# Choice of experts and placing of an image's rows behind the next image's score maxima, and waits for sent rows in thirds

## The chip, the cores and the metric

The kernel runs on one core of one Trainium2 chip. The metric is the device time of one execution in microseconds, the median of three runs. TensorE is called PE here, VectorE DVE, ScalarE ACT, GpSimd POOL and SyncE SP.

## What is computed

Eight images of 256 channels and 48 x 48 pixels go through a criss-cross attention and a mixture of experts:

```
x = x + gamma * (out_H + out_W)        # q, k, v of the normalised x; one softmax over a pixel's column and row (96 scores)
t = tokens(x)                          # 2304 tokens of 256 channels for each image
n = layernorm(t)
sel = sigmoid(n @ expert_sel.T)        # 32 experts
sel_val, sel_idx = top_k(sel, 2)       # two experts for each token
out = t + sum_e w[t, e] * relu(n @ keys[e]) @ values[e]
```

## The kernel before

Every engine has its own program, and semaphores tie them together. The first phase (up to 1218 us) walks over the images with `front(i)`; the second phase reads pages of 128 rows, each page of one expert, and applies that expert. Only the first phase is touched by the change.

`front(i)` for images 1 to 7 does the attention of image i and, between its steps, the gate of image i - 1; `front(0)` has no gate in it, and `back(7)` ends the last image. In the order in which PE goes through `front(i)`:

- the output projection of image i - 1, turns of both images, and the gate's logits of i - 1;
- six chunks of q and k: a matmul (L497), three ACT instructions that add the bias (L636 to L638), two of DVE (L894, L896), then the scores of the chunk's lines (`line_scores`, L487) and on DVE a copy by columns (`by_columns`, L883) and the maxima (`line_max`, L874);
- six groups of scores by columns with their maxima; the maxima are turned (L518, L521), DVE makes the negative maximum of each pixel (L919 to L924, `nm_ready`), and SP carries it through DRAM into two rows of QK (L279, L283, `nm_in`);
- the scores again with the maximum taken off (L534, here called the shifted scores), and ACT's exponentials;
- the values turned, `turn(o, n)` (L549) on PE and `keep(o, n)` on ACT; the softmax sums (L574, 96 matmuls that the profile shows as 192); `attend` (L561); DVE scales by the sums' reciprocal, which SP spreads over R (L290), and the next `front` begins.

The gate of image i - 1 stands in this as follows. DVE finds each token's eight largest gates (`choose_top`, L774) behind chunk 3, their indices (`choose_index`, L781) behind chunk 4, and the hits of the two chosen experts (`choose_hits`, L785 to L795) behind the last maximum by lines. PE ranks the hits (`rank`, L429 and L432, 28 matmuls) behind the turned maxima. DVE places the rows (`place`, L804 to L843) behind `nm_ready`: it reads the ranks out of banks 6 and 7 (`rank_used`, L806), writes the slot of each row (L832, `slot_ready`), and goes on with the owners of the pages. The sums go to bank 6, so PE waits for `rank_used` ahead of them. The scratch of choice and placing lies in Z, which `store_z` writes, so ACT waits for `slot_ready` ahead of it.

POOL waits for `slot_ready` and sends the rows of image i - 1 with 36 indirect DMAs (L339), each of 128 rows of `x2t`, and counts them on `row_sent`. `keep_tokens` in the next `front` writes the next image's rows to `x2t` on ACT (L624, nine copies) and waits ahead of the first for all rows sent.

Of the kernel before, what the change touches and what calls it, by code (L numbers as in the profile page):

```python
# [15 lines left out]
TOPK = 2  # L16
# [3 lines left out]
def build(nc, x, Wq, bq, Wk, bk, Wv, bv, gamma, expert_sel, keys, values, out):  # L20
    B, C, H, W = x.shape
    CQ = Wq.shape[0]
    E, _, HID = keys.shape
# [3 lines left out]
    NCH = H // ROWS  # L27
# [8 lines left out]
    TPB = NT // P  # L36
# [19 lines left out]
    with ExitStack() as ctx:  # L56
# [4 lines left out]
        def sem(name):  # L61
            return ctx.enter_context(nc.semaphore(name))
# [17 lines left out]
        R = sb("R", [P, NT])  # L80
# [38 lines left out]

        SG = sb("SG", [P, TPB, E])  # L120

        gate_at = Z[:, 0, :].rearrange("p (m t e) -> p m t e", t=TPB, e=E)
        OH = [gate_at[:, k] for k in range(TOPK)]
        hits = sb("hits", [P, TPB + 1, E], BF16)
        s_pos = gate_at[:, 2]
# [82 lines left out]
        tails_ready = sem("tails_ready")  # L208
        tails_set = sem("tails_set")
        prefilled = sem("prefilled")  # L210
        row_sent = sem("row_sent")
        owner_sum = sem("owner_sum")
        owner_ready = sem("owner_ready")
        pool_passed = sem("pool_passed")
# [13 lines left out]
        NCONST = 13  # L228
        VSTEPS = 3
        GSTEPS = 29  # L230
        SENT = 16 * TPB * TOPK
        FILLS = -(-NPAGE // UN)

        block = phase.enter_context(nc.Block())
# [13 lines left out]
        @block.sync  # L248
        def _(sp):
            sp.dma_start(X[0], x_d[0]).then_inc(x_loaded[0], 16)  # L250
            sp.dma_start(wq_raw, Wq).then_inc(w_loaded, 16)
            sp.dma_start(wk_raw, Wk).then_inc(w_loaded, 16)
            sp.dma_start(wv_raw, Wv.rearrange("(m p) c -> p m c", p=P)).then_inc(w_loaded, 16)
            sp.dma_start(es_raw, expert_sel).then_inc(w_loaded, 16)
            for k, bias in enumerate((bq, bq, bk)):
                sp.dma_start(bqk[k * CQ:(k + 1) * CQ, :], bias.rearrange("(p o) -> p o", o=1)).then_inc(w_loaded, 16)
            for m in range(CH):
                sp.dma_start(bvg[:, m:m + 1], bv[m * P:(m + 1) * P].rearrange("(p o) -> p o", o=1)).then_inc(w_loaded, 16)
            sp.dma_start(gam[:], gamma.rearrange("(o g) -> o g", o=1).broadcast_to([P, 1])).then_inc(w_loaded, 16)

            for k in range(2):
                sp.wait_ge(aug_ready, k + 1)
                for o in range(2):
                    sp.dma_start(QK[o][KQ:KX, k * NT:(k + 1) * NT].bitcast(F32), Z[0:4, 0, :]).then_inc(aug_placed, 16)
                sp.wait_ge(aug_placed, 32 * k + 32)

            def front(i, p, both):
                if not (isinstance(i, int) and i == B - 1):
                    if both:
                        sp.wait_ge(logits_ready, i * 3)  # L270
                        sp.sem_inc(sp_passed, 1)
                    nx = i + 1
                    d = x_d[bass.ds(nx, 1)].rearrange("o p c t -> (o p) c t")
                    sp.dma_start(X[1 - p], d).then_inc(x_loaded[1 - p], 16)

                sp.wait_ge(nm_ready, i + 1)
                sp.sem_inc(sp_passed, 1)
                for o in range(2):
                    sp.dma_start(nmax_d[o].rearrange("s (p j) -> p s j", j=L), NM[:, :, o, :]).then_inc(nm_out, 16)  # L279
                sp.wait_ge(nm_out, i * 32 + 32)  # L280
                sp.sem_inc(sp_passed, 1)
                for o in range(2):
                    sp.dma_start(QK[o][KM:KX, 0:NT].bitcast(F32), nmax_d[o]).then_inc(nm_in, 16)  # L283

                sp.wait_ge(rsum_ready, i + 1)
                sp.sem_inc(sp_passed, 1)
                sp.dma_start(rsum_d.rearrange("o (h w) -> (o h) w", h=H), SR[:]).then_inc(rsum_out, 16)
                sp.wait_ge(rsum_out, i * 16 + 16)
                sp.sem_inc(sp_passed, 1)
                sp.dma_start(R[:], rsum_d.broadcast_to([P, NT])).then_inc(rsum_in, 16)  # L290

            def back(i, p):
                pass

            images(sp, front, back)

        @block.gpsimd
        def _(pool):
# [31 lines left out]
            def send(i):  # L330

                pool.wait_ge(slot_ready, i + 1)
                pool.wait_ge(tails_ready, i + 1)
                if isinstance(i, int) and i == 0:
                    pool.wait_ge(prefilled, 16 * FILLS)
                pool.sem_inc(pool_passed, 1)
                for t in range(TPB):
                    for k in range(TOPK):
                        nc.gpsimd.indirect_dma_start(  # L339
                            out=slots_d, out_offset=bass.IndirectOffsetOnAxis(ap=slot[:, t, k:k + 1], axis=0),  # L340
                            in_=x2t[:, t, :], in_offset=None).then_inc(row_sent, 16)

            def front(i, p, both):
                pool.wait_ge(var_ready, i + 1)
# [10 lines left out]
                second(i)  # L355

            images(pool, front, back)
            pool.wait_ge(row_sent, B * SENT)


        stat_bank = [bank[b] for b in (0, 1, 6, 7)]
# [10 lines left out]
        def _(pe):  # L372
# [64 lines left out]
            def front(i, p, both):  # L437
# [83 lines left out]
                            last = nc.tensor.matmul(to[:, P + b * W + a:P + (b + 1) * W:2], ident[0:L, a * W + b:(a + 1) * W:2],  # L521
                                                    other[:], start=True, stop=True)
                last.then_inc(max_turned, 1)
                if both:
                    rank(i - 1)

                pe.wait_ge(nm_in, i * 32 + 32)
                for k in range(NJ):
# [36 lines left out]
                pe.wait_ge(xc_ready, i + 1)  # L565
                turn(0, 0)
                if both:

                    pe.wait_ge(rank_used, i)

                for o in range(2):
# [5 lines left out]
                for o in range(2):  # L577
                    if o == 1:
                        pe.wait_ge(z_col, i * NJ + NJ)
                        turn(1, 0)  # L580
                    for n in range(NCH):
                        if n + 1 < NCH:
                            turn(o, n + 1)
                        attend(o, n)
                        if o == 0 and n == 0:

                            pe.wait_ge(sums_kept, i + 1)
                            nc.tensor.transpose(bank[6][:, 0:P], SC[:], ident[:]).then_inc(sums_turned, 1)
# [14 lines left out]
        def _(act):  # L603
# [12 lines left out]
            def keep_tokens(i):  # L616

                if isinstance(i, int) and i == 0:
                    act.wait_ge(prefilled, 16 * FILLS)
                else:  # L620
                    act.wait_ge(row_sent, i * SENT)
                for k in range(HALF):
                    act.wait_ge(x2_turned, i * HALF + k + 1)
                    nc.scalar.activation(x2t[:, 2 * k:2 * k + 2, 0:C],  # L624
                                         stat_bank[(HALF + k) % 4][:].rearrange("p (t c) -> p t c", c=C),
                                         ACT.Copy, scale=0.5).then_inc(x2_kept, 1)

            def front(i, p, both):
# [42 lines left out]
                                       bank[k % 4][:, 0:CT].rearrange("p (w h) -> p w h", h=H)).then_inc(z_col, 1)  # L671

                keep(0, 0)
                if both:

                    act.wait_ge(slot_ready, i)
                act.wait_ge(sums_ready, i * 2 + 2)
                if both:
                    act.wait_ge(rsum_out, i * 16)
# [2 lines left out]
                for o in range(2):  # L682
                    if o == 1:
                        keep(1, 0)
                    for n in range(NCH):
                        if n + 1 < NCH:
                            keep(o, n + 1)
                        if o == 0:
                            store_z(n)
# [10 lines left out]
        def _(dve):  # L700
# [99 lines left out]
            def place(i, g):  # L800
# [27 lines left out]
                g.then(last)  # L828

                if not isinstance(i, int) or i > 0:  # L830
                    dve.wait_ge(row_sent, i * SENT)
                nc.vector.tensor_copy(slot[:], slotf[:]).then_inc(slot_ready, 1)  # L832

                g.then(tt(grow[0:E, 8, :], cum[0:E, :], ident[0:E, 0:E], ALU.mult))
# [14 lines left out]
            def front(i, p, both):  # L849
# [39 lines left out]
                for n in range(NCH):  # L889
                    cols = slice(n * CT, (n + 1) * CT)  # L890
                    kcols = slice(NT + n * CT, NT + (n + 1) * CT)
                    dve.wait_ge(qk_hi, i * NCH + n + 1)
                    b = bank[4 + n % 2]
                    stt(QK[1][2 * CQ:KQ, cols], b[0:CQ, 0:CT], bqk[0:CQ, 0:1], QK[1][0:CQ, cols].bitcast(F32),  # L894
                        ALU.add, ALU.subtract)
                    stt(QK[1][CQ:2 * CQ, kcols], b[2 * CQ:KQ, 0:CT], bqk[2 * CQ:KQ, 0:1], QK[1][2 * CQ:KQ, kcols].bitcast(F32),  # L896
                        ALU.add, ALU.subtract).then_inc(qk_ready, 1)
                    if n >= 1:
                        by_columns(n - 1)
                        line_max(n - 1)  # L900

                    if both and n == 1:
                        scale_logits(i - 1)
                    if both and n == 3:
                        choose_top(i - 1, g)
                    if both and n == 4:
                        choose_index(i - 1, g)
                by_columns(NCH - 1)
                for k in range(NCH - 1, NJ):
                    line_max(k)  # L910
                    if both and k == NCH - 1:
                        choose_hits(i - 1, g)
                dve.wait_ge(max_turned, i + 1)
                dve.wait_ge(maxed, i * NJ + NJ)
                if both:
# [7 lines left out]
                dve.wait_ge(nm_hi, i + 1)  # L923
                stt(NM[:, 1].bitcast(F32R), MX[:], -1.0, NM[:, 0], ALU.mult, ALU.subtract).then_inc(nm_ready, 1)  # L924
                if both:
                    place(i - 1, g)

                dve.wait_ge(sums_kept, i + 1)
# [346 lines left out]
```

## Time and profile before

| | |
|---|---|
| median of 3 runs | 1716.06 us (1715.91 to 1724.21) |
| the profiled execution | 1719.16 us, its span 1717.4 us |
| mean granted TensorE clock | 0.854 of 2.4 GHz |
| PE busy | 1284.7 us, 75% of the span |
| DVE busy | 874.9 us, 51% |
| ACT busy | 678.9 us, 40% |
| POOL busy | 660.1 us, 38% |

Busy shares are means over the whole span, and none of them is near 100%: what an image takes is set by chains of waits between engines. So the rows further down are of single stretches of an image. Times in rows count from the span's start. A row of a window gives the stretch, its length, busy us and instructions (x) of PE, of PE's weight loads, of DVE, ACT and POOL, and then PE's granted clock, the DMA share and GB/s. A clock of 1.00 is 2.4 GHz, 0.50 is 1.2 GHz; values between are stretches with some of each.

### The profile page before, as it was taken

Reading aid. Unit: us, or ns where it says so; the run is one execution under the profiler, and the core shown is the slowest. Engines: PE = TensorE matmul, PEld = TensorE weight load, DVE = VectorE, ACT = ScalarE, POOL = GpSimd, SP = SyncE. Lnnn points to the kernel's source line nnn. Section 1 sums busy time; section 2 is a strip of 40 time slices with the busy share of each in tenths; the row PEclk is TensorE's granted clock in tenths of the full one; section 3 lists DMA queues with packets and bytes.
Section 4 is the critical chain, followed back from the end, with each engine's and each line's share of the span. In section 5 each row is a group of like instructions: output and inputs, shape, how many; then the busy total and the mean of one; then the engine's idle time right before and its main releaser. Section 6 shows DMA issues by size and latency. Waiting matters only on the chain. (4 is left out here: it accounts for less than half of the span.)

```text
span 1717.4 us, 28595 instructions
## 1 busy us (share of the span) xinstructions
PE 1284.7 (75%) x9604; PEld 1103.4 (64%) x9605; DVE 874.9 (51%) x2544; ACT 678.9 (40%) x1619; POOL 660.1 (38%) x655
## 2 busy tenths in 40 slices
PE   3003996996996996996996996960299888888883
PEld 3002975974974975975975965850188777777772
DVE  4004087377278278278278377351344545555553
ACT  0004515515515515425425434410066555555551
POOL 4000010630720720620710711616177766666672
PEclk9556897996996996996996996975699999999996
DMA  9993001301301301301401300302666988999998
GB/s 321 340 337 118 29 1 57 112 30 58 122 20 58 129 14 58 122 27 53 134 24 44 132 4 15 122 7 87 160 195 203 322 297 305 315 341 333 317 314 316
DMA packets 136785, 257.34 MB, mean 150 GB/s; under 512 B 15440, under 2 KB 101808, under 8 KB 133552
## 3 DMA queue, kind: packets, MB, share of 16 engines
q1 hardware_dynamic: 59184, 114.04, 21.2%
q0 software_dynamic: 29184, 80.32, 12.5%
q10 hardware_dynamic: 48304, 61.48, 10.8%
q8 instruction: 71, 1.16, 0.3%
q14 instruction: 42, 0.34, 0.1%
HBM read 113.51 MB, written 142.12 MB: 149 GB/s over the span
## 5 line engine op out<-in xcount | busy, mean ns | idle before, releaser
L339 POOL DMA_INDIRECT slots_dram<-x2t,slot x288 | 284.4, 988 | 484.3 <-DVE slot L832 391.3
L1084 POOL DMA_INDIRECT y_dram<-ybuf,y_to x320 | 308.3, 963 | 176.2 <-DVE ybuf L1213 102.4
L1213 DVE SCALAR_TENSOR_TENSOR ybuf<-bank,weight,pages_in 128x256 f32<-128x256 f32 x320 | 152.7, 482 | 179.3 <-PE bank L1123 179.0
L1123 PE MATMUL bank<-vals_sb,hT 128*128 x640 | 204.9, 403 | 32.6 <-issue 14.9
L487 PE MATMUL bank<-QK 98*96 98x96 f32 x384 | 68.4, 335 | 192.9 <-DVE QK L896 176.2
L1114 PEld LDWEIGHTS bank<-xT,key 128*128 128x128 f32 x1280 | 199.0, 196 | 18.6 <-ACT xT L1150 0.7
L1114 PE MATMUL bank<-xT,key 128*128 128x128 f32 x1280 | 200.2, 280 | 0.3 <-ACT xT L1150 0.3
L487 PEld LDWEIGHTS bank<-QK 98*96 98x96 f32 x384 | 57.9, 239 | 219.9 <-issue 138.9
L561 PE MATMUL bank<-PT,XT 96*128 96x96 f32 x1536 | 182.5, 274 | 0.0
L561 PEld LDWEIGHTS bank<-PT,XT 96*128 96x128 f32 x1536 | 177.8, 192 | 0.0
L345 POOL TENSOR_TENSOR sv<-sv,mhalf 128x18 f32<-128x18 f32 x8 | 26.0, 3247 | 324.4 <-DVE sv L742 324.4
L1155 ACT ACTIVATE hT<-bank 64x128 f32<-64x128 f32 x320 | 86.4, 270 | 148.0 <-PE bank L1114 146.0
L1106 PE MATMUL bank<-ident,pages_in 128*128 128x128 f32 x640 | 127.4, 282 | 23.3 <-DMA pages_in<-slots_dram 23.0
L1148 ACT COPY key<-keys_sb 128x128 f32 x320 | 92.7, 290 | 119.8 <-DVE keys_sb L1246 73.4
L949 DVE TENSOR_TENSOR Z<-Z,bank 128x384 f32<-128x384 f32 x96 | 52.4, 553 | 157.2 <-PE bank L561 157.2
L1123 PEld LDWEIGHTS bank<-vals_sb,hT 128*128 128x128 f32 x640 | 99.8, 197 | 50.2 <-issue 49.9
L398 PE MATMUL bank<-Z,wvT 128*128 128x384 f32 x384 | 130.1, 487 | 1.9 <-DVE Z L941 1.9
L663 ACT COPY XT<-bank 96x512 f32<-96x512 f32 x192 | 104.3, 589 | 66.4 <-PE bank L549 66.4
L1150 ACT COPY xT<-bank 128x256 f32<-128x256 f32 x320 | 116.9, 365 | 5.5 <-PE bank L1106 5.3
L624 ACT ACTIVATE x2t<-bank 128x512 f32<-128x512 f32 x72 | 38.2, 612 | 183.3 <-PE bank L367 182.1
L894 DVE SCALAR_TENSOR_TENSOR QK<-bank,bqk,QK 32x384 fp32r<-32x384 f32 x48 | 29.2, 608 | 150.4 <-ACT QK L638 149.0
L1106 PEld LDWEIGHTS bank<-ident,pages_in 128*128 128x128 f32 x640 | 81.1, 145 | 30.9 <-DMA pages_in<-slots_dram 27.7
(165 smaller groups left out, 2157.4 us busy)
## 6 DMA issues: line engine op xcount, KB each, us to landing
pages_in<-slots_dram SPq DMA_DIRECT2D x80, 520.0 KB
slots_dram<-x2t ACTq DMA_DIRECT2D x26, 1560.0 KB, 15.9
y_in<-y_dram SPq DMA_DIRECT2D x48, 768.0 KB, 8.3
XB<-in_x SPq DMA_DIRECT2D x8, 2304.0 KB, 8.7
out_dram<-o_out ACTq DMA_DIRECT2D x48, 384.0 KB, 3.0
R<-rsum_row SPq DMA_DIRECT2D x8, 1152.0 KB, 6.5
y_dram<-ybuf,y_to POOLq DMA_INDIRECT x320
slots_dram<-x2t,slot POOLq DMA_INDIRECT x288
```

Source lines behind the costliest of these rows:

```text
L339: nc.gpsimd.indirect_dma_start(out=slots_d, out_offset=bass.IndirectOffsetOnAxis(ap=slot[:, t, k:k + 1], axis=0), in_=x2t[:, t, :], in_off ...
L398: last = nc.tensor.matmul(bank[2 + (k + 2) % 4][:, 0:CT], wvT[:, c, m * P:(m + 1) * P], Z[:, c, n * CT:(n + 1) * CT], start=(c == 0), stop ...
L487: last = nc.tensor.matmul(bank[k % 4][0:L, l * L:(l + 1) * L], QK[o][0:KM, t:t + L], QK[o][0:KM, NT + t:NT + t + L], start=True, stop=True)
L561: last = nc.tensor.matmul(bank[k % 4][:, l * L:(l + 1) * L], XT[:, n % 2, l, c * P:(c + 1) * P], PT[o][:, n * PAIRS + l, :], start=True, s ...
L663: nc.scalar.copy(XT[:, n % 2, 2 * h:2 * h + 2, :], bank[4 + k % 2][0:L, :].rearrange("p (r c) -> p r c", r=2)).then_inc(xt_ready[o], 1)
L1084: nc.gpsimd.indirect_dma_start(out=y_d, out_offset=bass.IndirectOffsetOnAxis(ap=y_to[:, u % UN:u % UN + 1], axis=0), in_=ybuf[:, u % UN, : ...
L1106: last = nc.tensor.transpose(bank[u % 2][:, c * P:(c + 1) * P], pages_in[:, u // PG % RING, u % PG, c * P:(c + 1) * P], ident[:])
L1114: last = nc.tensor.matmul(bank[2 + u % 4][:, 0:P], key[:, u % XR, c:c + 2, :], xT[:, u % XR, c, :], start=(c == 0), stop=(c == CH - 1))
L1123: nc.tensor.matmul(bank[6 + u % 2][:, 0:C], hT[:, u % XR, :], vals_sb[:, bass.ds(e, 1), :], start=True, stop=True).then_inc(y_ready, 1)
L1148: nc.scalar.copy(key[:, u % XR, 0:CH], keys_sb[:, :, bass.ds(e, 1), :].rearrange("p c o h -> p c (o h)"))
L1150: nc.scalar.copy(xT[:, u % XR], bank[u % 2][:, 0:C].rearrange("p (c t) -> p c t", c=CH)).then_inc(page_kept, 1)
L1213: stt(ybuf[:, u % UN, :], bank[6 + u % 2][:, 0:C], weight[:, r, u % PG:u % PG + 1], pages_in[:, r, u % PG, 0:C], ALU.mult, ALU.add).then_i ...
```

## The change

- `choose_top`, `choose_index` and `choose_hits` leave the chunk loop and stand on DVE behind `nm_ready`, ahead of `place`.
- `rank` leaves the place behind the turned maxima and stands on PE behind the shifted scores and `turn(0, 0)`; `turn(0, 1)`, which stood behind the sums, stands between it and the wait for `rank_used`. ACT's `keep(0, 1)` moves with it.
- The scratch lies in R instead of Z. ACT's wait for `slot_ready` goes; SP waits for it ahead of the spreading of the sums over R.
- `row_sent` becomes three semaphores, one for each third of the tokens, and `keep_tokens` waits for a third ahead of every third copy.

```diff
-        gate_at = Z[:, 0, :].rearrange("p (m t e) -> p m t e", t=TPB, e=E)
+        gate_at = R[:].rearrange("p (m t e) -> p m t e", t=TPB, e=E)
...
-        row_sent = sem("row_sent")
+        row_sent = [sem(f"row_sent{q}") for q in range(3)]
...
@@ sync, front
                 sp.wait_ge(rsum_out, i * 16 + 16)
                 sp.sem_inc(sp_passed, 1)
+                if both:
+                    sp.wait_ge(slot_ready, i)
+                    sp.sem_inc(sp_passed, 1)
                 sp.dma_start(R[:], rsum_d.broadcast_to([P, NT])).then_inc(rsum_in, 16)
@@ gpsimd, send
-                            in_=x2t[:, t, :], in_offset=None).then_inc(row_sent, 16)
+                            in_=x2t[:, t, :], in_offset=None).then_inc(row_sent[t // THIRD], 16)
@@ tensor, front
                 last.then_inc(max_turned, 1)
-                if both:
-                    rank(i - 1)
...
                 turn(0, 0)
                 if both:
-
+                    rank(i - 1)
+                turn(0, 1)
+                if both:
                     pe.wait_ge(rank_used, i)
...
-                        if n + 1 < NCH:
+                        if n + 1 < NCH and (o, n) != (0, 0):
                             turn(o, n + 1)
@@ scalar, keep_tokens
-                else:
-                    act.wait_ge(row_sent, i * SENT)
                 for k in range(HALF):
+                    if k % 3 == 0 and not (isinstance(i, int) and i == 0):
+                        act.wait_ge(row_sent[k // 3], i * SENT)
                     act.wait_ge(x2_turned, i * HALF + k + 1)
@@ scalar, front
                 keep(0, 0)
-                if both:
-
-                    act.wait_ge(slot_ready, i)
+                keep(0, 1)
...
-                        if n + 1 < NCH:
+                        if n + 1 < NCH and (o, n) != (0, 0):
                             keep(o, n + 1)
@@ vector, place
-                    dve.wait_ge(row_sent, i * SENT)
+                    for q in range(3):
+                        dve.wait_ge(row_sent[q], i * SENT)
@@ vector, front
-                    if both and n == 3:
-                        choose_top(i - 1, g)
-                    if both and n == 4:
-                        choose_index(i - 1, g)
...
-                    if both and k == NCH - 1:
-                        choose_hits(i - 1, g)
...
                 stt(NM[:, 1].bitcast(F32R), MX[:], -1.0, NM[:, 0], ALU.mult, ALU.subtract).then_inc(nm_ready, 1)
                 if both:
+                    choose_top(i - 1, g)
+                    choose_index(i - 1, g)
+                    choose_hits(i - 1, g)
                     place(i - 1, g)
```

On DVE, this is what stood from the indices of chunk 4 to the start of the placing in `front(1)` (topi and topf are indices, MW and MH the maxima by lines and by columns, NM the negative maximum, grow small rows of the placing):

```order
L781 MAX_INDEX topi<-top,SG 128x8 x18
L894 SCALAR_TENSOR_TENSOR QK<-bank,bqk,QK 32x384
L896 SCALAR_TENSOR_TENSOR QK<-bank,bqk,QK 32x384
...
L785 CAST topf<-topi 128x36
L788 TENSOR_TENSOR Z<-eidx,topf 128x576 x2
L790 TENSOR_TENSOR hits<-Z 128x576
...
L874 TENSOR_REDUCE MH<-bank 96x4 x6
L919 TENSOR_REDUCE MX<-bank 24x96 x2
L922 TENSOR_SCALAR NM<-MX 24x192
L924 SCALAR_TENSOR_TENSOR NM<-MX,NM 24x192
L804 TENSOR_TENSOR grow<-bank,filled 128x32
```

And this stands there now:

```order
L878 TENSOR_REDUCE MH<-bank 96x4 x6
L917 TENSOR_REDUCE MX<-bank 24x96 x2
L920 TENSOR_SCALAR NM<-MX 24x192
L922 SCALAR_TENSOR_TENSOR NM<-MX,NM 24x192
L777 MAX top<-SG 128x8 x18
L784 MAX_INDEX topi<-top,SG 128x8 x18
L788 CAST topf<-topi 128x36
L791 TENSOR_TENSOR R<-eidx,topf 128x576 x2
L793 TENSOR_TENSOR hits<-R 128x576
...
L807 TENSOR_TENSOR grow<-bank,filled 128x32
```

The three steps of the choice have moved from ahead of NM to behind it, with nothing of the next image between them and the placing.

On PE, this is the end of the ranks and what followed up to the first `attend` of `front(1)` (PT holds the exponentials, XT the turned values):

```order
L432 MATMUL bank<-hits,ones_b 128x64
L432 MATMUL bank<-hits,ones_b 128x32
L534 MATMUL bank<-QK 96x96 x48
L549 MATMUL bank<-ident,xc 96x128 x8
L574 MATMUL bank<-PT,pick 48x48 x96
L549 MATMUL bank<-ident,xc 96x128 x8
L561 MATMUL bank<-PT,XT 128x96 x8
```

And this is the same stretch now, its middle rows of the ranks left out:

```order
L526 MATMUL bank<-MH,ident 24x24 x4
L537 MATMUL bank<-QK 96x96 x48
L552 MATMUL bank<-ident,xc 96x128 x8
L434 MATMUL bank<-hits,below 128x288
...
L437 MATMUL bank<-hits,ones_b 128x32
L552 MATMUL bank<-ident,xc 96x128 x8
L579 MATMUL bank<-PT,pick 48x48 x96
L564 MATMUL bank<-PT,XT 128x96 x8
```

The ranks have moved from ahead of the shifted scores (which wait for `nm_in`) to behind them, and a second set of eight turns from behind the sums to ahead of them.

## Rows read from the trace of the kernel before

**Rows 1.** The page's first part: busy us, share of the span, instructions.
```profile
PE 1284.7 (75%) x9604; PEld 1103.4 (64%) x9605; DVE 874.9 (51%) x2544; ACT 678.9 (40%) x1619; POOL 660.1 (38%) x655
```
**Rows 2.** Busy time in windows, last bias addition to first `attend`: image 2, then all seven.
```profile
403.27:443.06 39.79, 28.97 (x337) 26.95 (x338) 26.41 (x95) 16.33 (x21) 7.77 (x8) 0.70 0.08 26
...
sum 282.91, PE 212.81 PEld 195.73 DVE 183.90 ACT 114.93 POOL 52.10; mean PE 30.40 PEld 27.96 DVE 26.27 ACT 16.42 POOL 7.44
```
**Rows 3.** Timeline of ACT, image 2: start, length, instruction; in brackets the idle time before.
```profile
402.70 0.57 ACT L638 ACTIVATE QK<-bank,bqk 32x384 fp32r<-32x384 f32 x1
```
**Rows 4.** Timeline of DVE, image 2, chunk 4 to the negative maximum.
```profile
400.32 1.76 DVE L774 MAX8 top<-SG 128x8 f32<-128x32 f32 x18
...
404.91 0.08 DVE L781 MATCH_VALUE_LOAD topi<-top,SG 128x8 f32 x1
...
407.93 0.61 DVE L894 SCALAR_TENSOR_TENSOR QK<-bank,bqk,QK 32x384 fp32r<-32x384 f32 x1
...
411.85 0.17 DVE L785 CAST topf<-topi 128x36 f32<-128x36 uint32 x1
...
414.46 2.87 DVE L874 TENSOR_REDUCE MH<-bank 96x4 f32<-96x384 f32 x6
...
420.04 0.35 DVE L924 SCALAR_TENSOR_TENSOR NM<-MX,NM 24x192 fp32r<-24x192 f32 x1
```
**Rows 5.** Timeline of DVE, image 0 (no gate in it), chunk 5 to the negative maximum.
```profile
155.53 0.61 DVE L894 SCALAR_TENSOR_TENSOR QK<-bank,bqk,QK 32x384 fp32r<-32x384 f32 x1
...
166.30 0.35 DVE L924 SCALAR_TENSOR_TENSOR NM<-MX,NM 24x192 fp32r<-24x192 f32 x1
```
**Rows 6.** Windows of image 0: wait for `nm_in`, shifted scores, `turn(0, 0)`, sums, `turn(0, 1)`.
```profile
166.65:171.40 4.75, 0.00 (x1) 0.00 (x1) 0.00 (x1) 0.00 (x0) 0.00 (x0) 0.50 0.06 16
171.40:179.11 7.71, 7.71 (x48) 7.71 (x49) 0.00 (x0) 5.27 (x11) 0.00 (x0) 0.50 0.01 2
179.11:180.97 1.86, 1.86 (x11) 1.44 (x10) 0.00 (x0) 1.16 (x3) 0.00 (x0) 0.50 0.00 0
180.97:191.54 10.57, 10.57 (x194) 10.52 (x194) 0.00 (x0) 0.58 (x1) 0.00 (x0) 0.81 0.01 2
191.54:192.39 0.85, 0.85 (x9) 0.85 (x9) 0.00 (x0) 0.52 (x3) 0.00 (x0) 1.00 0.00 0
```
**Rows 7.** Windows of the ranks: `front(1)`, `front(2)`, and the sum of all seven.
```profile
292.99:298.00 5.01, 5.00 (x30) 3.35 (x28) 1.20 (x4) 0.00 (x0) 0.00 (x0) 0.54 0.06 15
418.79:422.37 3.58, 3.58 (x30) 2.70 (x28) 1.28 (x4) 0.00 (x0) 0.00 (x0) 0.76 0.05 13
...
sum 30.39, PE 30.38 PEld 21.35 DVE 8.59 ACT 0.00 POOL 0.00; mean PE 4.34 PEld 3.05 DVE 1.23 ACT 0.00 POOL 0.00
```
**Rows 8.** Windows of the sums in images 1 and 5, shortest and longest of seven.
```profile
306.94:316.16 9.22, 9.22 (x194) 9.16 (x194) 2.90 (x12) 0.58 (x1) 5.96 (x6) 0.95 0.21 74
...
812.87:824.75 11.88, 11.88 (x194) 11.83 (x194) 2.37 (x11) 0.58 (x1) 8.43 (x9) 0.71 0.26 91
```
**Rows 9.** Windows of the shifted scores up to `turn(0, 0)`, the sum of images 1 to 7.
```profile
sum 42.30, PE 42.29 PEld 42.30 DVE 39.61 ACT 33.25 POOL 0.00; mean PE 6.04 PEld 6.04 DVE 5.66 ACT 4.75 POOL 0.00
```
**Rows 10.** Timeline of DVE, image 2, the placing.
```profile
422.51 0.81 DVE L806 TENSOR_TENSOR Z<-bank,filled 128x288 f32<-128x288 f32 x2
...
431.95 0.18 DVE L832 CAST slot<-slotf 128x36 uint32<-128x36 f32 x1
...
434.39 0.15 DVE L843 TENSOR_TENSOR pages<-pages,grow 128x1 f32<-128x1 f32 x1
```
**Rows 11.** Timeline of POOL: the last send in `front(2)` and the last in `front(7)`.
```profile
478.76 0.96 POOL L339 DMA_INDIRECT slots_dram<-x2t,slot  x1 [0.30 <-issue]
...
1116.90 0.96 POOL L339 DMA_INDIRECT slots_dram<-x2t,slot  x1 [0.30 <-issue]
```
**Rows 12.** Timeline of ACT: `keep_tokens` in `front(3)` and in `back(7)`.
```profile
494.89 5.03 ACT L624 ACTIVATE x2t<-bank 128x512 f32<-128x512 f32 x9 [22.83 <-PE bank L367]
...
1126.27 4.51 ACT L624 ACTIVATE x2t<-bank 128x512 f32<-128x512 f32 x9 [19.86 <-PE bank L367]
```

More of the change, by code:

```diff
@@ L230, in build @@
         GSTEPS = 29
-        SENT = 16 * TPB * TOPK
+        THIRD = TPB // 3
+        SENT = 16 * THIRD * TOPK
         FILLS = -(-NPAGE // UN)
@@ L357, in _ @@
             images(pool, front, back)
-            pool.wait_ge(row_sent, B * SENT)
+            for q in range(3):
+                pool.wait_ge(row_sent[q], B * SENT)
         stat_bank = [bank[b] for b in (0, 1, 6, 7)]
@@ L830, in place @@
                 if not isinstance(i, int) or i > 0:
-                    dve.wait_ge(row_sent, i * SENT)
+                    for q in range(3):
+                        dve.wait_ge(row_sent[q], i * SENT)
                 nc.vector.tensor_copy(slot[:], slotf[:]).then_inc(slot_ready, 1)
```

## The prediction

> **What bounds the kernel now.** I read the page's busy shares first: PE leads with 75% [rows 1], and no engine is full, so an image's time is a chain. Then I followed one image in the timelines, engine by engine, and found the part that the change touches: from the last bias addition of ACT, which the change leaves where it is, to the first `attend`. Then I measured this stretch in all seven images with a gate in them, with PE's granted clock. The reader is to see three things.
>
> First, the stretch takes 39.79 us in image 2 and 282.91 us over seven images, a mean of 40.42 [rows 2]. What lies behind it (attend, normalise, projection) is paced by PE and its partners, with the same instructions before and after. So the change is worth seven times what this stretch gains or loses.
>
> Second, DVE holds up the front of it. In image 2 ACT's last bias addition ends at 403.27 [rows 3], but DVE takes chunk 5 only at 407.93: eighteen maxima (1.76 us from 400.32) and the indices (from 404.91) stand ahead of it. The hits (411.85 to 414.46) then stand ahead of the column maxima, and the negative maximum ends at 420.39 [rows 4]. Image 0 shows the same steps with no gate in them: 155.53 to 166.65, that is 11.12 us from chunk 5 to the negative maximum, against 12.46 in image 2 [rows 4, 5].
>
> Third, the clock. In image 0 it is 0.50 from the wait for `nm_in` through the shifted scores and the turn, and it rises within the sums [rows 6]. In images 1 to 7 the ranks fill part of the wait, the clock rises in or behind them, and the shifted scores take 42.30 / 7 = 6.04 us up to the turn [rows 9], against 7.71 in image 0 [rows 6]. Image 0 is thus the best picture of the new order, but for the ranks.
>
> **The change, part by part.**
>
> *The choice off the chunk loop.* DVE can take chunk 5 some 0.03 us behind ACT's end (in image 2 at 403.30 in place of 407.93), and the maximum follows 11.12 us later. With the maximum at 414.4 for 420.39 this is worth 6.0 us in image 2. The choice itself then takes 1.76 + 3.0 + 2.6 = 7.4 us on DVE behind the maximum; only the ranks wait for it. They stand behind 4.75 + 7.71 + 1.86 = 14.3 us of PE's path [rows 6], so this wait is hidden by 7 us. Without that cover, every us of choice would be paid.
>
> *The ranks onto the path.* They lay in SP's 4.75 us round trip and cost nothing there. Behind the turn they cost their full length. Bounds are 5.01 us, nearly all at the low clock (0.54), and 3.58 us with half of the stretch at the high one; the mean of seven is 30.39 / 7 = 4.34 [rows 7]. I take 4.0, between mean and best: PE has worked without a pause for 9.6 us when the ranks begin, where now it comes to them from waiting for the maxima, so the clock should not rise later in them than now.
>
> *The shifted scores.* With no ranks ahead of them I price them as in image 0: 7.71, and 6.04 is the other end [rows 6, 9].
>
> On this the Trainium skill bears, in "TensorE: Matmul & The Clock Gate", section "HAM oscillation — how this bites in real kernels": a wait for a DMA between two bursts lets the clock fall back, so that each burst begins slow. The trace agrees: with an empty wait the burst behind it ran at 0.50 for 7.71 us [rows 6]. Taking the matmuls out of that wait is what the rule speaks against; in my sum that is the 1.67 us between 7.71 and 6.04.
>
> *The wait for `rank_used`.* DVE's L806 ends at 423.32, and PE's ranks at 422.37 [rows 7, 10]: 0.95 us, and I take 1.05 with the step back to PE. `turn(0, 1)` lies in it (0.85 at the high clock [rows 6]), so the turn is free, and it no longer stands between the sums and `attend`: I put 0.1 there for 0.85.
>
> *The sums.* If the clock rises in the ranks, the sums run at 1.00. The shortest took 9.22 at 0.95 [rows 8]; I take 9.2, and the other end is 10.57 as in image 0 [rows 6].
>
> Sum of the stretch after: 0.03 + 11.12 + 4.75 + 7.71 + 1.86 + 4.0 + 1.05 + 9.2 + 0.1 = 39.82 us, against 40.42: 0.6 us gained an image, 4.2 us over seven.
>
> *Image 0* gains nothing and gets `turn(0, 1)` ahead of its sums, at the low clock like the first turn: about 1.86 paid for 0.85 saved, a loss of 1.0 us.
>
> *The placing* goes on 434.54 - 423.32 = 11.2 us past L806 on DVE [rows 10]. DVE's next work (the reciprocal of the sums) waits for 9.2 us of sums and a turned copy behind the first `attend`, some 11.4 us, so it ends just in time. If it does not, only the reciprocal and SP's spreading are late, and the multiplication by R stands behind the whole first half of `attend`.
>
> *SP's new wait.* Queued behind it are the spreading over R and the next `front`'s transfers. `slot_ready` comes 432.13 - 423.32 = 8.8 us past L806 [rows 10], before the sums end, and SP reaches the wait only after the sums are stored. Cost nothing. ACT's dropped wait was met 10 us early: nothing gained.
>
> *Rows sent later.* `slot_ready` now stands 432.13 against `attend` at 443.06 [rows 2, 10], 10.9 us ahead of it; after the change 9.3 - 8.8 = 0.5 us ahead. The 36 sends thus start and end 10.4 us later in the image. In image 2 the last ends at 479.72 and `keep_tokens` begins at 494.89 [rows 11, 12]: 15.2 us of room shrink to 4.8, and the third that is sent last is wanted only behind six of nine copies (5.03 us), 3.4 us later still. POOL's next instruction is wanted after that. In `back(7)` the room is 1126.27 - 1117.86 = 8.4 us [rows 11, 12]: with 3.0 us for six copies it misses by about a us with the landing, once. I put 0.3. The split in thirds is what keeps this at nothing; the three waits in place of one are met.
>
> Total: 4.2 - 1.0 - 0.3 = 2.9 us less. The profiled execution took 1719.16 us, its span 1717.4, and 2.9 off that is 1716.3; the median of the runs is 3.1 lower, 1716.06, so 1713 us in its terms. 0.5% (8.6 us) is about what a measurement of this kernel can tell from no change; this is within it.
>
> **The rivals.**
>
> *A, the clock is kinder.* The column scores, now in one go, and the unbroken run from the shifted scores to the ranks lift the clock early. For it: the ranks of image 2 were done in 3.58 us, at 0.76 [rows 7]. Against it: image 0 had its column scores in one go too and stayed at 0.50 up to the sums. Price: shifted scores of 6.04 give 0.6 + 1.67 = 2.27 us an image, 1701; with ranks of 3.58 also, 2.69 an image, 18.8 - 1.3 = 17.5 us, 1698.5.
>
> *B, the clock stays low through ranks and sums.* It ends on the other side. The ranks cost 5.01 and the sums 10.57 as in image 0: 0.6 - 1.01 - 1.37 = -1.8 us an image, 13.8 us with the rest, 1730. It decides from the point where the rise comes behind the ranks. For it: the sums of image 5 took 11.88 at 0.71 [rows 8] though its ranks stood shortly before. Against it: even the slow ranks of the first image ended above the low clock, at 0.54 [rows 7].
>
> Between them stands a rule of the same page, section "Part 4: PE-mode transpose": turns do not count as work that releases the clock. By it only the ranks themselves could lift it, late in them. That gives ranks of 5.01 and sums of 9.2, 0.4 us lost an image, 1720; the trace agrees so far as the turn in image 0 ran at 0.50 throughout [rows 6].
>
> *C, rows arrive late.* DVE slows POOL's sends, or a send stalls, and `keep_tokens` waits for the last third by 1 to 2 us an image: 1720 to 1727. Against it: 8 us of room in image 2.
>
> *D, the maxima come no earlier,* since something other than DVE's choice holds the chunks. Then the ranks are simply added: 7 x 5 us, 1750. Against it: DVE goes from the indices to chunk 5 without a pause [rows 4].
>
> **How the numbers follow.** The forecast 0.50, its own range 1709 to 1720 (ranks 3.6 to 5.0, sums 9.2 to 9.6); A 0.26; B 0.13; C 0.07; D 0.04. Faster by over 0.5% are A and 0.06 of the forecast: 0.32. Slower are B, D and a little of C: 0.19. Within: 0.49. The range runs from A's far end to B's price, 1698 to 1730, and leaves D and the tails out.
>
> **What would show it.** In the profile after: the negative maximum some 11.1 us behind DVE's chunk 5 in every image; shifted scores of 7 to 8 us at 0.50; ranks of 3.6 to 5 us on PE's path with no idle time ahead of them, so the choice is hidden; the sums at 1.00, 9.2 us, and `attend` right behind; no idle time of ACT ahead of its seventh copy in `keep_tokens`. The forecast is wrong if the shifted scores are below 6.5 us (A), if the sums are above 10 us (B), or if the copies wait for rows (C).

## The result and the profile after

The changed kernel takes 1711.17 us in the median (1703.96 to 1719.41, 20 runs), the kernel before 1720.32 us (1713.83 to 1725.72, 20 runs): a ratio of 0.9947, 95% interval 0.9932 to 0.9962. That is 9.2 us less, three times the 2.9 us of the forecast and a little more than the 0.5% that was put down as no change.

The two profiled executions show only 3.8 us of it (spans 1717.4 and 1713.6 us). Up to the last row sent the changed kernel is 9.3 us ahead: its last send starts at 1200.5 us in the row below (instruction, count, shortest, median and longest ns, first and last start), before it was 1209.8. The second phase, in which no instruction differs, then took 512.1 us for 506.6. In the other profiles of this study that phase takes 505 to 513 us, so a single profile's span says less than its stretches do. From `attend` to the next image's last bias addition, summed over the seven gaps, the two profiles take 602 us each: the gain doesn't lie there.

```profile
L343 POOL DMA_INDIRECT slots_dram<-x2t,slot x288: 956/960/1498, 317.8 to 1200.5; - x144
```

Windows of the profile after: the stretch from the last bias addition to the first `attend` (image 2, then the seven images), the shifted scores up to the turn (seven), the ranks (images 2 and 5, seven), the sums (image 2, seven):

```profile
403.02:441.15 38.13, 28.20 (x332) 26.80 (x332) 24.80 (x100) 17.53 (x19) 0.00 (x0) 0.69 0.01 3
...
sum 274.26, PE 204.62 PEld 192.31 DVE 175.69 ACT 122.71 POOL 0.00; mean PE 29.23 PEld 27.47 DVE 25.10 ACT 17.53 POOL 0.00
...
sum 54.01, PE 54.00 PEld 54.01 DVE 19.42 ACT 36.85 POOL 0.00; mean PE 7.71 PEld 7.72 DVE 2.77 ACT 5.26 POOL 0.00
...
428.35:431.37 3.02, 3.02 (x31) 2.45 (x30) 0.00 (x0) 0.58 (x1) 0.00 (x0) 0.92 0.00 0
...
803.93:808.55 4.62, 4.62 (x31) 3.26 (x30) 0.00 (x0) 0.58 (x1) 0.00 (x0) 0.59 0.00 0
...
sum 26.60, PE 26.60 PEld 20.32 DVE 0.00 ACT 4.07 POOL 0.00; mean PE 3.80 PEld 2.90 DVE 0.00 ACT 0.58 POOL 0.00
...
432.38:441.22 8.84, 8.84 (x193) 8.78 (x193) 8.16 (x18) 0.56 (x2) 0.00 (x0) 1.00 0.01 2
...
sum 61.88, PE 61.87 PEld 61.50 DVE 57.60 ACT 3.91 POOL 0.00; mean PE 8.84 PEld 8.79 DVE 8.23 ACT 0.56 POOL 0.00
```

The stretch takes 274.26 / 7 = 39.18 us for 40.42 [rows 2], and 7 x 1.24 = 8.7 us of the gain lie in it. The shifted scores take 7.72 us for 6.04 [rows 9], the ranks stand on the path with 3.80 us, and the sums take 8.84 us at the full clock in every image, where before they took 9.22 to 11.88 [rows 8]. The seven sums before:

```profile
sum 70.41, PE 70.41 PEld 70.03 DVE 15.26 ACT 4.07 POOL 47.77; mean PE 10.06 PEld 10.00 DVE 2.18 ACT 0.58 POOL 6.82
```

From 10.06 to 8.84 is 1.22 us an image, as much as the whole stretch gained. The other steps cancel: the maximum comes 5.44 us earlier, the step to `attend` takes 0.92 and the turn 0.13 less; the shifted scores cost 1.68 more, the ranks 3.80, and the wait behind them 1.01.

DVE in image 2 after, from chunk 5 to the hits:

```profile
403.05 0.61 DVE L898 SCALAR_TENSOR_TENSOR QK<-bank,bqk,QK 32x384 fp32r<-32x384 f32 x1 [0.94 <-ACT QK L643]
...
413.98 0.35 DVE L922 SCALAR_TENSOR_TENSOR NM<-MX,NM 24x192 fp32r<-24x192 f32 x1
414.25 1.75 DVE L777 MAX8 top<-SG 128x8 f32<-128x32 f32 x18
...
420.86 0.76 DVE L793 TENSOR_TENSOR hits<-R 128x576 bf16<-128x576 f32 x1
```

Chunk 5 now waits for ACT (the bracket), where before it came out of the indices [rows 4]; the negative maximum ends 11.28 us behind it, and the hits are there at 421.6.

PE in image 2 after, from the shifted scores to `attend`:

```profile
418.92 7.91 PE L537 MATMUL bank<-QK 100*96 100x96 f32 x48 [6.00 <-DMA QK<-nmax_rows]
426.63 1.93 PE L552 MATMUL bank<-ident,xc 128*96 128x128 f32 x8
428.35 0.45 PE L434 MATMUL bank<-hits,below 128*128 128x288 bf16 x1
...
429.36 2.01 PE L437 MATMUL bank<-hits,ones_b 128*128 128x320 bf16 x18
431.22 1.05 PE L552 MATMUL bank<-ident,xc 128*96 128x128 f32 x8
432.38 8.84 PE L579 MATMUL bank<-PT,pick 96*48 96x48 f32 x192
441.15 2.02 PE L564 MATMUL bank<-PT,XT 96*128 96x96 f32 x16
```

Behind the wait of 6.00 us, which is SP's round trip, no bracket follows: PE waits neither for the hits (there since 421.6, wanted at 428.35) nor ahead of `attend`. In image 0, on the same engine:

```profile
178.93 3.69 PE L552 MATMUL bank<-ident,xc 128*96 128x128 f32 x16
182.54 9.06 PE L579 MATMUL bank<-PT,pick 96*48 96x48 f32 x192
...
206.88 3.67 PE L552 MATMUL bank<-ident,xn 128*96 128x128 f32 x16 [0.89 <-ACT Z L675]
```

### The profile page after: what moved, and what is told of

It reads as the page before. It is cut to its first block and busy times, and to the rows that moved or that the text cites. A ratio compares the mean times of both kernels' runs of the same rounds, so it can differ in the third digit from the quotient of the medians.

```text
span 1713.6 us, 28609 instructions
## 1 busy us (share of the span) xinstructions
PE 1280.9 (75%) x9604; PEld 1105.9 (65%) x9605; DVE 880.5 (51%) x2544; ACT 683.4 (40%) x1619; POOL 659.1 (38%) x655
## 5 line engine op out<-in xcount | busy, mean ns | idle before, releaser
L1151 ACT COPY xT<-bank 128x256 f32<-128x256 f32 x320 | 116.9, 365 | 11.6 <-PE bank L1107 11.3
## 6 DMA issues: line engine op xcount, KB each, us to landing
slots_dram<-x2t ACTq DMA_DIRECT2D x26, 1560.0 KB, 15.8
```

The lines of the kernel that those rows point to most:

```text
L1151: nc.scalar.copy(xT[:, u % XR], bank[u % 2][:, 0:C].rearrange("p (c t) -> p c t", c=CH)).then_inc(page_kept, 1)
```

## The experiments

All ratios are to the kernel before, run on the same chip in the same rounds. "The stretch" is the one above, as a mean of images 1 to 7. It comes from one profile each: e3 and e7, with the order on PE of the changed kernel, gave 38.85 and 39.37 us beside its 39.18, so some tenths of a us between two runs say little.

### e2: the choice back in the chunk loop

```diff
                     if both and n == 1:
                         scale_logits(i - 1)
+                    if both and n == 3:
+                        choose_top(i - 1, g)
+                    if both and n == 4:
+                        choose_index(i - 1, g)
...
+                    if both and k == NCH - 1:
+                        choose_hits(i - 1, g)
...
                 if both:
-                    choose_top(i - 1, g)
-                    choose_index(i - 1, g)
-                    choose_hits(i - 1, g)
                     place(i - 1, g)
```

> The changed kernel with choose_top, choose_index and choose_hits back in the chunk loop; the ranks stay behind the turn. Theory (the choice holds up the maxima, and the ranks cost their length wherever nothing covers them): the negative maximum ends 16.9 us after the last bias addition in place of 11.5, the rest of the stretch is as in the changed kernel, 44.6 us in all; 5.4 us an image, 38 us more than the changed kernel, ratio to the kernel before about 1.017. Rival (what holds the maxima is not the choice): no difference to the changed kernel, ratio 0.995.

Ratio 1.0174 (1.0145 to 1.0204). The last bias addition and the negative maximum in image 2, then the stretch, seven images:

```profile
404.39 0.57 ACT L643 ACTIVATE QK<-bank,bqk 32x384 fp32r<-32x384 f32 x1
...
422.38 0.35 DVE L928 SCALAR_TENSOR_TENSOR NM<-MX,NM 24x192 fp32r<-24x192 f32 x1
...
sum 315.43, PE 211.29 PEld 196.99 DVE 171.98 ACT 122.31 POOL 0.00; mean PE 30.18 PEld 28.14 DVE 24.57 ACT 17.47 POOL 0.00
```

45.06 us, 5.9 more than in the changed kernel, and the ratio is 2.3% above that kernel's. The maximum ends 17.77 us behind the last bias addition in image 2, and 17.4 as a mean of seven, for 11.46 in the changed kernel. So the choice did hold up the maxima, and the ranks behind the turn are paid in full: this half of the change alone loses what the ranks cost and the clock takes.

### e8: the ranks back ahead of the shifted scores

```diff
                 last.then_inc(max_turned, 1)
+                if both:
+                    rank(i - 1)
...
                 turn(0, 0)
-                if both:
-                    rank(i - 1)
                 turn(0, 1)
```

> The changed kernel with the ranks back ahead of the shifted scores; the choice stays behind the negative maximum. Theory (the ranks wait for the hits, 7.4 us behind the maximum, and PE takes the shifted scores only behind them; the clock is raised by the ranks): shifted scores begin 7.4 + 5.0 = 12.4 us behind the maximum in place of 4.7, and take 4.3 to 6.5 in place of 7.7; the ranks' 3.8 leave the path behind them, and with them 1 us of waiting for their use becomes turn time; a stretch of 40.5 to 43 us against 39.2, ratio to the kernel before 1.000 to 1.010. Rival (the shifted scores after ranks are as slow as now): 43 to 44 us, ratio 1.010 to 1.015.

Ratio 0.999 (0.9968 to 1.0012). Windows: the ranks of image 4, the shifted scores of image 2 and of seven, the stretch of seven:

```profile
674.06:679.31 5.25, 5.25 (x29) 3.70 (x30) 0.22 (x3) 0.00 (x0) 0.00 (x0) 0.50 0.00 0
...
424.77:428.90 4.13, 4.13 (x54) 4.13 (x50) 3.67 (x12) 3.58 (x10) 0.00 (x0) 1.00 0.02 4
...
sum 31.73, PE 31.73 PEld 31.73 DVE 28.26 ACT 26.88 POOL 0.00; mean PE 4.53 PEld 4.53 DVE 4.04 ACT 3.84 POOL 0.00
...
sum 279.53, PE 191.88 PEld 173.52 DVE 190.65 ACT 114.68 POOL 30.95; mean PE 27.41 PEld 24.79 DVE 27.24 ACT 16.38 POOL 4.42
```

PE in image 2:

```profile
420.81 0.42 PE L434 MATMUL bank<-hits,below 128*128 128x288 bf16 x1 [8.77 <-DVE hits L793]
...
424.77 4.29 PE L539 MATMUL bank<-QK 100*96 100x96 f32 x48
```

PE waits 8.77 us for the hits, so the shifted scores begin 11.3 us behind the maximum here and 12.2 as a mean of seven, for 4.7. But right behind the ranks they take 4.53 us for 7.72, and the stretch is 39.93 us, only 0.75 longer than in the changed kernel and shorter than the 40.5 that the theory put as its least. The whole kernel loses the gain of the change. The rival, scores as slow as in the changed kernel, fell: what runs ahead of the shifted scores sets their price.

### e1: the wait filled with matmuls

```diff
                 last.then_inc(max_turned, 1)
+                for _ in range(13):
+                    nc.tensor.matmul(bank[7][:].rearrange("p (t e) -> p t e", e=P), below[:],
+                                     ones_b[:].rearrange("p (o e) -> p o e", o=1).broadcast_to([P, 4, P]), start=True, stop=True)
```

> The changed kernel with 13 matmuls of 512 columns added on PE behind the turned maxima, into a bank that nothing reads; they fill the wait for the maxima's rows. Theory (the clock sets the price of what follows that wait): the shifted scores up to the turn take 5.4 to 6.5 us in place of 7.72, the ranks 2.6 to 3.5 in place of 3.80, the sums stay at 8.84, and the stretch from the last bias addition to attend falls from 39.2 to about 36.5 us; 15 to 25 us off the whole against the changed kernel, ratio to the kernel before 0.980 to 0.987. Rival (the shifted scores are paced by ACT's exponentials and the semaphores between them): they stay at 7.7, the ranks at 3.8, and the ratio stays at 0.995.

Ratio 0.9874 (0.9845 to 0.9902). Windows: the shifted scores of image 1, of seven, the stretch of seven:

```profile
289.78:294.02 4.24, 4.24 (x49) 4.24 (x49) 2.90 (x10) 3.66 (x10) 0.00 (x0) 0.98 0.00 0
...
sum 35.25, PE 35.24 PEld 35.25 DVE 19.82 ACT 29.46 POOL 0.00; mean PE 5.03 PEld 5.04 DVE 2.83 ACT 4.21 POOL 0.00
...
sum 254.35, PE 215.13 PEld 183.03 DVE 176.38 ACT 116.36 POOL 0.00; mean PE 30.73 PEld 26.15 DVE 25.20 ACT 16.62 POOL 0.00
```

Matmuls that compute nothing of use take 2.8 us an image off (36.34 us): the shifted scores fall to 5.04 us, 4.24 where the clock was at 0.98. That is the clock's price by itself, with the order of the changed kernel. The ranks fell less than expected, to 3.60: in all seven images the clock had dropped again by the turn (0.50 there) and rose only within the ranks (0.62 to 0.89). The ratio lies just outside the expected range.

### e4: the turns in the wait

```diff
+                pe.wait_ge(mx_ready, i + 1)
+                pe.wait_ge(xc_ready, i + 1)
+                turn(0, 0)
+                turn(0, 1)
                 pe.wait_ge(nm_in, i * 32 + 32)
...
-                pe.wait_ge(xc_ready, i + 1)
-                turn(0, 0)
                 if both:
                     rank(i - 1)
-                turn(0, 1)
-                if both:
                     pe.wait_ge(rank_used, i)
```

On ACT, `keep(0, 0)` and `keep(0, 1)` stand ahead of the exponentials.

> The changed kernel with turn(0, 0) and turn(0, 1) moved into PE's wait for the maxima's rows, and ACT's copies of them ahead of the exponentials. Theory: the turn's 1.72 us leave the path and the wait for the ranks' use stays, so 1.7 us an image and some 3.5 us in image 0 are gained, 15 us, ratio to the kernel before about 0.986; if turns do lift the clock, the shifted scores fall below 7 us as well and the ratio is 0.980. Rival (turns in the wait do nothing for the clock and the ranks, now 1.7 us earlier, run wholly at the low clock): shifted scores 7.7, ranks 5.0, and of 1.7 us an image 1.2 are lost again: ratio 0.992.

Ratio 0.9863 (0.9827 to 0.9899). Windows: the turns in image 1, first and second half, and the pause behind them; the shifted scores of images 1 and 4, of seven; the stretch of seven:

```profile
285.49:287.29 1.80, 1.80 (x9) 1.49 (x9) 1.77 (x16) 0.58 (x1) 0.00 (x0) 0.50 0.04 10
287.29:288.83 1.54, 1.54 (x9) 1.07 (x8) 1.40 (x18) 1.03 (x2) 0.00 (x0) 0.66 0.06 12
288.83:290.70 1.87, 0.01 (x2) 0.00 (x1) 1.87 (x25) 1.85 (x3) 0.00 (x0) 1.00 0.06 20
...
290.70:297.71 7.01, 7.01 (x49) 6.99 (x50) 2.87 (x10) 5.20 (x12) 0.00 (x0) 0.57 0.01 2
...
664.15:672.06 7.91, 7.91 (x49) 7.88 (x50) 2.90 (x10) 5.79 (x12) 0.00 (x0) 0.50 0.01 3
...
sum 53.57, PE 53.56 PEld 53.38 DVE 19.88 ACT 38.99 POOL 0.00; mean PE 7.65 PEld 7.63 DVE 2.84 ACT 5.57 POOL 0.00
...
sum 262.84, PE 212.38 PEld 194.05 DVE 175.23 ACT 122.95 POOL 0.00; mean PE 30.34 PEld 27.72 DVE 25.03 ACT 17.56 POOL 0.00
```

37.55 us, 1.6 less: the turn's length has left the path. The windows of the scores in e4 to e6 run to their modelled end, 0.2 us past the start of the ranks. In five of seven images the scores stay at 0.50, though 3.7 us of turns ran 1.5 us ahead of them. In images 1 and 2 the clock rose within the turns (0.66 over the second half of them in both), stood at 1.00 in the pause, and fell within the scores, which took 0.9 us less; the ranks behind them then took 4.96 and 4.98 us. With nothing in the wait (the changed kernel, e2, e3, e7) the scores took 7.9 us to their modelled end in every image. As a mean the ranks took 4.28 us for 3.80: a part of what the rival expected.

The Trainium skill says in "TensorE: Matmul & The Clock Gate", section "Part 4: PE-mode transpose", that transposes, which the turns are, don't bring the full clock as other matmuls do. Five of the seven images agree; the 0.66 of images 1 and 2 does not.

### e5: the turns and seven matmuls in the wait

```diff
+                fill(2)
                 pe.wait_ge(mx_ready, i + 1)
                 pe.wait_ge(xc_ready, i + 1)
                 turn(0, 0)
+                fill(1)
                 turn(0, 1)
+                fill(4)
```

`fill` is the added matmul of e1, so many times.

> The kernel with both turns in the wait, and seven added matmuls of 512 columns around and between them, into a bank that nothing reads, so that PE hardly pauses. Theory (the clock sets the price of what follows the wait, and the turns' place is worth their length): shifted scores of 4.8 to 6 us in place of 7.7, the ranks right behind them 2.6 to 3.8, a stretch of 34.5 to 36 us against 37.55 with the turns alone; ratio to the kernel before 0.976 to 0.981. Rival (between turns, seven matmuls don't lift the clock): 37.5 us and 0.986.

Ratio 0.9703 (0.9658 to 0.9748), beyond what was expected. Windows: the shifted scores and the stretch, seven images:

```profile
sum 33.02, PE 33.00 PEld 32.84 DVE 19.24 ACT 28.86 POOL 0.00; mean PE 4.71 PEld 4.69 DVE 2.75 ACT 4.12 POOL 0.00
...
sum 244.17, PE 203.28 PEld 178.02 DVE 174.77 ACT 115.59 POOL 0.00; mean PE 29.04 PEld 25.43 DVE 24.97 ACT 16.51 POOL 0.00
```

Seven matmuls among the turns bring the shifted scores from 7.65 to 4.71 us, and the stretch to 34.88: where turns alone lift the clock in some images, with these it was above 0.50 in all. The ranks stayed at 4.5 us, which the theory had put at 3.8 or less.

### e6: and the sums in a bank of their own

```diff
                 if both:
                     rank(i - 1)
-                    pe.wait_ge(rank_used, i)
+                pe.wait_ge(xt_ready[0], i * NJ + 4)
...
-                        last = nc.tensor.matmul(bank[6][0:H, (1 + o) * P:(1 + o) * P + W], ...
+                        last = nc.tensor.matmul(bank[5][0:H, o * P:o * P + W], ...
...
                             pe.wait_ge(sums_kept, i + 1)
+                            if both:
+                                pe.wait_ge(rank_used, i)
```

> As the kernel with turns and seven matmuls in the wait, and the softmax sums in bank 5 in place of bank 6, so that PE waits for the ranks' use only ahead of the turned sums. Theory (the wait for the ranks' use is 1.01 us of PE's path in each of seven images): 7 us less than that kernel, 0.4%, ratio 0.972 to 0.977. Rival (the placing now ends behind the turned sums and takes back the us): no difference.

Ratio 0.9688 (0.9642 to 0.9734), the fastest here, 3.1% below the kernel before and below the 0.972 expected. Its interval overlaps that of e5, so the ratio doesn't tell the two apart. The start of the sums in image 4 of e5, then the same of this run, and its stretch, seven images:

```profile
665.14 8.84 PE L589 MATMUL bank<-PT,pick 96*48 96x48 f32 x192 [1.01 <-DVE R L819]
...
651.44 8.84 PE L589 MATMUL bank<-PT,pick 96*48 96x48 f32 x192
...
sum 226.62, PE 195.24 PEld 173.87 DVE 168.62 ACT 114.70 POOL 0.00; mean PE 27.89 PEld 24.84 DVE 24.09 ACT 16.39 POOL 0.00
```

The wait of 1.01 us ahead of the sums is gone, and PE waits for the placing nowhere else in the seven images, so the rival, a placing that takes it back, fell. The stretch, 32.37 us, is 2.5 less than in e5, of which 1.0 is the wait; the rest is that the ranks of this profile took 3.4 us for 4.5 and the shifted scores 4.43 for 4.71. That rest can't be credited to the edit: the profiled execution of this run was the fastest of its five (1657.64 us, median 1668.35), that of e5 the slowest of its four (1676.87, median 1673.51), and the medians lie 5.2 us apart, not the 17.6 of the stretches. Why the clock was kinder in this execution stays open.

### e3: one wait for all thirds

```diff
+                else:
+                    for q in range(3):
+                        act.wait_ge(row_sent[q], i * SENT)
                 for k in range(HALF):
-                    if k % 3 == 0 and not (isinstance(i, int) and i == 0):
-                        act.wait_ge(row_sent[k // 3], i * SENT)
```

> The changed kernel with keep_tokens waiting for all three thirds ahead of its first copy, as the kernel before waited for all rows. Theory (the rows have landed 1 us or more before the first copy in every image): no difference to the changed kernel, ratio to the kernel before 0.993 to 0.997. Rival (the thirds are what keeps the later sends from costing): 1 to 3 us an image, ratio 0.999 to 1.006.

Ratio 0.9927 (0.9905 to 0.9949). The window from the last send's end to the first copy of `keep_tokens` in `back(7)`, the narrowest of seven:

```profile
1109.34:1111.43 2.09, 1.29 (x9) 0.77 (x8) 0.62 (x1) 0.00 (x0) 0.00 (x0) 1.00 0.18 64
```

The copy starts 2.09 us behind the last send's end with the one wait, 2.10 with the thirds, and 5 us or more in the other images. The split bought nothing here; it is room for a send that stalls.

### e7: a longer choice

```diff
                     choose_index(i - 1, g)
+                    for spare in (s_pos, s_add):
+                        for t in range(TPB):
+                            last = tt(spare[:, t, :], SG[:, t, :], SG[:, t, :], ALU.mult)
                     choose_hits(i - 1, g)
```

> The changed kernel with 36 small DVE instructions added between the indices and the hits, into scratch that is overwritten later; some 3.5 to 4.5 us that make the choice longer. Theory (the choice lies 6.8 us behind the cover of the wait, the shifted scores and the turn): the hits come 3 us or so ahead of the ranks in place of 6.8, and the stretch and the time stay as in the changed kernel, ratio to the kernel before 0.992 to 0.997. Rival (DVE's work behind the maxima is on the path, through the placing or the sends): 3.5 to 4.5 us an image, ratio 1.009 to 1.013.

Ratio 0.9914 (0.9889 to 0.994). Windows from the hits to the ranks, then the stretch, seven images:

```profile
sum 22.36, PE 22.36 PEld 21.44 DVE 1.96 ACT 16.27 POOL 0.00; mean PE 3.19 PEld 3.06 DVE 0.28 ACT 2.33 POOL 0.00
...
sum 275.56, PE 203.63 PEld 191.37 DVE 202.49 ACT 122.94 POOL 0.00; mean PE 29.09 PEld 27.34 DVE 28.93 ACT 17.56 POOL 0.00
```

The hits come 3.19 us ahead of the ranks for 6.84 in the changed kernel, and the stretch is 39.37 us, the same within what profiles differ. 3.6 us of DVE work cost nothing: the choice is covered.

## Why the prediction came out as it did

**Direction and, in the main, mechanism held.** The maximum comes 11.46 us behind the last bias addition (11.15 forecast, 16.9 before); e2 shows that the choice was what held it. The ranks cost their length on the path, the wait for the hits is hidden with 6.8 us to spare (7 forecast; e7), and the shifted scores behind an empty wait take 7.72 us (7.71 forecast); e1, e5 and e8 show that this is the clock and not ACT's pace. In these steps image 0 was indeed the picture of the new order.

**The size did not.** The forecast was 2.9 us, within no change; measured are 9.2. Faster by over 0.5% had a chance of 0.32, most of it for the kinder clock of A, which did not come. That the 1713 us of the forecast lie only 2 us from the 1711.17 measured is luck: they were counted from the median of three runs, 4.3 us below that of twenty. And the forecast's own range doesn't follow from its bounds: ranks of 3.6 to 5.0 and sums of 9.2 to 9.6 give 1710 to 1723, not 1709 to 1720. The terms that were mis-sized:

- *The sums*, 9.2 forecast, 8.84 measured. I took the shortest of before, and that one still had a clock of 0.95, so about a tenth of it ran at 0.50 [rows 8]. At 1.00 it is 8.84 in every image: 7 x 0.36 = 2.5 us.
- *The ranks*, 4.0 forecast, 3.80 measured: 1.4 us over seven. This one moves with the clock from execution to execution: 3.41 in the profile of e3, 3.81 in that of e7.
- *The step to `attend`*, 0.1 forecast. In the windows `attend` begins 0.07 us before the sums' modelled end: 1.2 us over seven.
- *Image 0*, where I put a loss of 1.0 us. The second turn did cost 1.8 us (3.69 us for both against 1.86 for one), but the sums behind it took 9.06 us for 10.57 [rows 6], and 0.85 behind them went: from chunk 5's bias to `attend` it gained 0.8 us. I had priced the turn and left out that the sums then start nearer to the rise of the clock.
- *The first turn*, 1.86 forecast as in image 0, 1.72 measured as a mean: 1.0 us over seven.

Against these stands the maximum, which came 0.31 us later than in the sum (in images 1, 5 and 7 DVE is still at chunk 4 when ACT's last bias addition ends, and takes chunk 5 0.5 to 0.6 us behind it, not 0.03): 2.2 us over seven. The remaining steps differ by 0.04 us an image or less, together 0.5 us, and the 0.3 us put down for late rows did not come. So the stretch gives 7 x (39.82 - 39.18) = 4.5 us more than forecast, image 0 1.8 us and the rows 0.3, which makes 2.9 into 9.5, beside the 9.3 us by which the first phase is shorter. That this also meets the 9.2 us of the medians so well is partly luck, as a term like the ranks differs by 2.8 us over seven images from one profile to the next.

**The rivals.** A (a kinder clock) fell as described: the shifted scores ran at 0.50 in all seven images; only the ranks came below the mean of before. B (a low clock through ranks and sums) did not come: the clock rose within the ranks each time, at the latest in image 5 (0.59), and the sums were at 1.00. Ranks of 5.01 us, the case put between A and B, did not come either: they took 3.02 to 4.62, so the rise came earlier in them than forecast there. C (late rows): none, and not even in `back(7)`, where I had put 0.3 us: I moved its sends back by the 10.4 us of image 2, but its room shrank from 8.4 to 2.1 us, by 6.3. e3 shows that one wait would have done. D fell with e2.

**Not tried:** `turn(0, 1)` ahead of the sums, and the scratch in R with SP's new wait, each by itself. That the turn lies free behind the ranks is seen in e4: with it gone from there, PE waits the same 1.01 us ahead of the sums. In the profile after, the rows' slots stand at 441.24 us in image 2 and SP sends the sums' store at 444.45, and only behind it comes the wait, ahead of the load at 446.75; that SP's wait costs nothing is read from that, not shown by a run.

## What to carry to other kernels

Before moving matmuls out of a wait, ask what they did for the clock of the work behind them: here 28 matmuls that looked free were worth 1.7 us in the next step, and taking them away gave back a third of what the move gained. Price a moved step at both levels of the clock, from rows at 0.50 and at 1.00, and follow where the rise will now fall: each later term changes too. Where a wait on the path can't be shortened, put useful matmuls in it; where there are only turns, a few idle matmuls among them can pay (e5).

## What the runs showed of the hardware

- The same 48 matmuls of the shifted scores took 7.72 us at 0.50 and 4.13 us at 1.00 (image 2 of e8). ACT's twelve exponentials held them at neither: at 0.50 ACT sat idle 0.15 us ahead of each, at 1.00 they ran without a pause in 4.66 us, ended 1.1 us behind the scores, and the second turn waited 0.56 us for ACT.
- Those 48 matmuls, 7.71 us with PE busy throughout, and the turn behind them left the clock at 0.50 in all seven images of the changed kernel; it rose within the 28 matmuls of the ranks. Turns alone in the wait lifted it in two of seven images (e4), seven matmuls of 512 columns among them in all (e5).
- The softmax sums, 96 matmuls of 48 columns, took 8.84 us at 1.00 and 11.88 us at 0.71 [rows 8]. From these two, 0.71 being 58% of the time at 0.50, an estimate for all of them at 0.50 is 15.8 us: less than double.
- The turn of the second half, 206.88 us in image 0 after, took 3.67 us for 2.50 before: behind a pause of 0.89 us the clock fell (0.54 over the turn), in two of eight images. The same pause stands there in the other six, and in all eight of the kernel before, and the clock held.
